# Repeating expert gates over 64 rows: by DMA through a DRAM scratch, or by selection matmuls

### What is the reference?

```python
def _L0_ffn_ref(features, ...):
    E, D, H, TOP_K = (6, 64, 64, 2)
    rh = relu(features @ router_w1 + router_b1)
    expert_logits = softmax(rh @ router_w2 + router_b2)
    top_w, top_i = top_k(expert_logits, TOP_K)
    routing_weights = softmax(top_w)
    h1 = relu(einsum('bsd,edh->bseh', features, expert_w1) + expert_b1)
    h2 = relu(einsum('bseh,ehf->bsef', h1, expert_w2) + expert_b2)
    expert_out = einsum('bsef,efo->bseo', h2, expert_w3) + expert_b3
    ...
    return sum(sel * routing_weights[..., None], axis=2)
```

### What does the change do?

The nine selection matmuls of a batch, their ring uses and the matrix `sel` are gone. The SyncE queue instead writes each chunk of `gT` (6 rows of 384 values) to a small DRAM tensor, waits until that has landed, and reads it back twice, each time repeated over 64 partitions, into `spread_gates[c]` in SBUF. This `spread` of a batch stands behind the output stores in SyncE's body, so ahead of the next body's load of the corner features. VectorE reads the repeated gates there. The product of chunk 0 moves from slots 5 and 6 into slot 6, its down projection from before to after slot 6 on TensorE, and its `finish` from slot 6 to slot 7. In the last bodies, which have no sampling, SyncE runs the same spreads between the stores.

```diff
-RING_USES += [("rest", "gate1", 2), ("rest", "down", 1)]
+RING_USES += [("rest", "down", 1)]
...
-RING_USES += [("rest", "gate2", m) for m in range(PAIRS)] + [("rest", "down", 2)]
+RING_USES += [("rest", "down", 2)]
...
-RING_USES += [("experts", "gate0", m) for m in range(PAIRS)] + [("experts", "down", 0)]
-RING_USES += [("nobody", "skipped", 0)]
+RING_USES += [("experts", "down", 0)]
...
-RING_USES += [("experts", "gate1", m) for m in range(PAIRS - 1)]
...
+        spread_gates = [sb(f"spread_gates{c}", [P, PAIRS, CW]) for c in range(CHUNKS)]
...
+            def spread(f):
+                for c in range(CHUNKS):
+                    sp.wait_ge(gT_ready, f * CHUNKS + c + 1)
+                    at = slice(c * CW, (c + 1) * CW)
+                    sp.dma_start(gate_rows[:, at], gT[0:EXPERTS, at]).then_inc(rows_out, 16)
+                    sp.wait_ge(rows_out, 16 * (f * CHUNKS + c + 1))
+                    for half in range(2):
+                        rows = gate_rows[half::2, at].unsqueeze(0).to_broadcast([CH, PAIRS, CW])
+                        sp.dma_start(spread_gates[c][half * CH:(half + 1) * CH], rows).then_inc(spread_in[c], 16)
...
                 if not isinstance(b, int) or b >= 3:
                     store(b - 3)
+                if active("experts", b):
+                    spread(b - 2)
...
-            def spread_gates(b, f, c, pairs):
-
-                pe.wait_ge(gT_ready, f * CHUNKS + c + 1)
-                for m in pairs:
-                    use = (f"gate{c}", m)
-                    ring_free(b, *use)
-                    nc.tensor.matmul(ring[:, bank(*use), 0:CW], sel[:, m, :], gT[:, c * CW:(c + 1) * CW],
-                                     start=True, stop=True).then_inc(full_of(*use), 1)
...
-                pe.wait_ge(read_of(f"gate{c}", PAIRS - 1), reads(f, f"gate{c}", PAIRS - 1))
+                pe.wait_ge(gated, (f * CHUNKS + c + 1) * PAIRS)
...
             def move_gates(f, c):
                 act.wait_ge(gates_turned, f * CHUNKS + c + 1)
+                if due(f):
+                    act.wait_ge(gated, PAIRS * ((f - 1) * CHUNKS + c + 1))
...
             def gate_units(f, c, pairs):
+                dve.wait_ge(spread_in[c], 32 * (f + 1))
+                last = ("down", (c - 1) % CHUNKS)
+                if due(f if c == 0 else f + 1):
+                    dve.wait_ge(full_of(*last), fulls(f - 1 if c == 0 else f, *last))
                 for m in pairs:
-                    use = (f"gate{c}", m)
-                    dve.wait_ge(full_of(*use), fulls(f, *use))
                     unit = (f"up{c}", PAIRS + m)
                     dve.wait_ge(read_of(*unit), reads(f, *unit))
-                    V.tensor_tensor(a3[:, m, :], ring[:, bank(*use), 0:CW], a2[:, m, :], ALU.mult).then_inc(read_of(*use), 1)
+                    V.tensor_tensor(a3[:, m, :], spread_gates[c][:, m, :], a2[:, m, :], ALU.mult).then_inc(gated, 1)
                     yield
```

More of the change, by code:

```diff
@@ L130, in build @@
           lnb_in, wo2_in, bo2_in, a_in, h0_in, bst_in, cst_in, mt_in, rw1_in, rb1_in, rw2_in,
-          w1_in, b1_in, w2_in, b2_in, w3_in, b3_in, sel_in, out):
+          w1_in, b1_in, w2_in, b2_in, w3_in, b3_in, out):
     with ExitStack() as ctx:
@@ L167, in build @@
         b3 = sb("b3", [P, NW])
-        sel = sb("sel", [P, PAIRS, P])
         SAMPLING_CONSTS = [(corner_w, wtab), (wqo, wqo_in), (bo1, bo1_in), (lng, lng_in), (lnb, lnb_in),
@@ L173, in build @@
                   (mt, mt_in), (rw1, rw1_in), (rb1, rb1_in), (rw2, rw2_in), (w1, w1_in), (b1, b1_in),
-                  (w2, w2_in), (b2, b2_in), (w3, w3_in), (b3, b3_in), (sel, sel_in)]
+                  (w2, w2_in), (b2, b2_in), (w3, w3_in), (b3, b3_in)]
         qc = sb("qc", [P, 2, QUERIES])
@@ L321, in build @@
         gT_ready = sem("gT_ready")
+        spread_in = [sem(f"spread_in{c}") for c in range(CHUNKS)]
+        rows_out = sem("rows_out")
+        gated = sem("gated")
         out_done = [sem(f"out_done{k}") for k in range(CHUNKS)]
+        gate_rows = nc.dram_tensor("gate_rows", [EXPERTS, PADW], F32).ap()
         block = ctx.enter_context(nc.Block())
@@ L381, in body @@
                     store(b - 3)
+                if active("experts", b):
+                    spread(b - 2)
             def tail():
-                for f in range(BATCH - 3, BATCH):
-                    store(f)
+                for b in range(BATCH, BATCH + LAG["rest"]):
+                    store(b - 3)
+                    if active("experts", b):
+                        spread(b - 2)
                 for c in range(CHUNKS):
@@ L611, in before @@
                         experts_up(b, g, 2, 0)
-                        spread_gates(b, g, 1, (2,))
                     if nxt:
@@ L643, in before @@
                         turn_gates(f, 1)
-                        spread_gates(b, f, 0, (0, 1))
                 if t == 6:
@@ L647, in before @@
                         mix(b, s, 1, (2,), nxt, E)
-                    if E:
-                        experts_down(b, f, 0)
                 if t == 7:
@@ L669, in after @@
                             router_hidden(b, f, c)
-                    if R:
-                        spread_gates(b, g, 2, (0, 1))
                 if t == 2:
@@ L674, in after @@
                         turn_x2(b, s, 1, nxt)
-                    if R:
-                        spread_gates(b, g, 2, (2,))
                     if M:
@@ L695, in after @@
                         turn_gates(f, 2)
-                        spread_gates(b, f, 0, (2,))
                     if M:
                         mix(b, s, 1, (0, 1), nxt, E)
-                if t == 6 and M:
-                    mix(b, s, 2, (0, 1), nxt, E)
+                if t == 6:
+                    if M:
+                        mix(b, s, 2, (0, 1), nxt, E)
+                    if E:
+                        experts_down(b, f, 0)
                 if t == 7 and E:
                     experts_up(b, f, 1, 1, (2,))
-                    spread_gates(b, f, 1, (0, 1))
             def start():
@@ L1368, in slot_chains @@
                      [norm1_stats(b, par, (0, 1, 2))] * S,
-                     [gate_units(f, 0, (0, 1))] * E + [run(add_mixed(s, 1 - par, 0), norm2_stats(s, 1 - par, chunk(0)))] * M),
-                    ([gate_units(f, 0, (2,))] * E,
-                     [],
+                     [run(add_mixed(s, 1 - par, 0), norm2_stats(s, 1 - par, chunk(0)))] * M),
+                    ([],
+                     [gate_units(f, 0, (0, 1, 2))] * E,
                      [norm1_stats(b, par, (3, 4, 5))] * S,
-                     [run(add_mixed(s, 1 - par, 1), norm2_stats(s, 1 - par, chunk(1)))] * M + [finish(f, par, 0)] * E),
+                     [run(add_mixed(s, 1 - par, 1), norm2_stats(s, 1 - par, chunk(1)))] * M),
                     ([weight_corners(b + 2)] * nxt2,
-                     [],
+                     [finish(f, par, 0)] * E,
                      [norm1_stats(b, par, (6,))] * S,
@@ L1458, in _constants @@
     reftab = np.broadcast_to(pix, (TILES, P, HEADS, 2)).reshape(TILES, P, OFFSETS).transpose(1, 0, 2)
-    sel = np.zeros((P, PAIRS, P), np.float32)
-    for e in range(EXPERTS):
-        sel[e, e // 2, (e % 2) * CH:(e % 2 + 1) * CH] = 1.0
     return {
@@ L1466, in _constants @@
         "rank_in": np.broadcast_to(np.arange(EXPERTS, 0, -1, dtype=np.float32), (P, EXPERTS)),
-        "sel_in": sel,
     }
```

### Where does the old version spend its time?

The page is one execution under the profiler, slowest core; times in us unless marked ns, Lnnn a source line. Parts: engine busy times, 40 slices in busy tenths (PEclk is TensorE's granted clock), DMA queues, the critical chain, the costliest instruction groups (busy, mean ns, idle before and its releaser), DMA issues.

```text
span 1604.5 us, 30809 instructions
## 1 busy us (share of the span) xinstructions
PE 1424.4 (89%) x9696; PEld 1177.9 (73%) x9696; DVE 1216.6 (76%) x3810; ACT 731.8 (46%) x1937; POOL 1058.3 (66%) x1036
## 2 busy tenths in 40 slices
PE   2465688999999999999999999999999999999897
PEld 1455676878878787878778787878778786877564
DVE  3276878878888878888798878878798878877422
ACT  0213335464544536454544536354544536463532
POOL 2777777776767777676767777776767777770000
PEclk9877799999999999999999999999999999999999
DMA  4343434334343334333333334343333333330000
GB/s 128 101 128 99 128 100 129 99 105 123 100 124 103 121 98 133 88 109 118 103 118 102 118 102 132 86 112 114 103 118 102 121 100 103 96 110 17 6 7 8
DMA packets 75343, 160.82 MB, mean 100 GB/s; under 512 B 38688, under 2 KB 40224, under 8 KB 72992
## 3 DMA queue, kind: packets, MB, share of 16 engines
q0 software_dynamic: 49152, 134.28, 28.6%
q1 hardware_dynamic: 26016, 24.39, 5.0%
HBM read 154.09 MB, written 4.51 MB: 99 GB/s over the span
## 4 chain that ended last, share of the span: by engine, by line
PE 48%; POOL 21%; issue 14%; DVE 12%; ACT 2%; DMA 1%; DVEq 0%; SPq 0%; POOLq 0%; ACTq 0%
POOL G L412 21%; PE kv L475 8%; PE tbank L463 6%; PE ring L588 5%; PE ring L579 4%; PE ring L600 4%; PE pA L438 3%; PE pA L530 3%; PE ring L575 2%; PE ring L549 2%; PE pB L530 2%; PE pB L557 2%; DVE av L1136 2%; DVE states L1207 1%; PE ring L509 1%
## 5 line engine op out<-in xcount | busy, mean ns | idle before, releaser
L412 POOL DMA_INDIRECT G<-in_fm_rows,idx x1024 | 1050.9, 1026 | 389.2 <-issue 306.2
L475 PE MATMUL kv<-wkv,sT 128*128 128x128 f32 x2048 | 278.3, 293 | 80.6 <-DVE prodv L1129 71.7
L475 PEld LDWEIGHTS kv<-wkv,sT 128*128 128x128 f32 x2048 | 261.1, 206 | 106.7 <-DVE prodv L1129 91.6
L1105 DVE TENSOR_TENSOR G<-G,w 128x1024 f32<-128x1024 f32 (+1 forms) x256 | 269.3, 1052 | 45.5 <-DMA G<-in_fm_rows,idx 45.5
L463 PE MATMUL tbank<-ident,G 128*128 128x128 f32 x2048 | 253.3, 279 | 17.4 <-ACT G L771 17.4
L463 PEld LDWEIGHTS tbank<-ident,G 128*128 128x128 f32 x2048 | 238.6, 146 | 30.9 <-ACT G L771 17.7
L771 ACT ACTIVATE G<-G,w 128x64 f32<-128x64 f32 x640 | 161.1, 335 | 193.6 <-DMA G<-in_fm_rows,idx 193.5
L825 ACT ACTIVATE a<-ring,b 128x384 f32<-128x384 f32 x288 | 165.9, 579 | 147.6 <-PE ring L579 101.9
L762 ACT ACTIVATE sT<-tbank 128x512 f32<-128x512 f32 x256 | 146.1, 589 | 131.5 <-PE tbank L463 130.6
L1312 DVE TENSOR_TENSOR a<-ring,a 128x384 f32<-128x384 f32 x144 | 79.3, 553 | 101.7 <-PE ring L588 101.3
L575 PE MATMUL ring<-X,w 128*128 128x384 f32 x288 | 115.0, 512 | 22.0 <-DVE fin L1322 8.1
(11 more groups left out here) (133 smaller groups left out, 1986.6 us busy)
## 6 DMA issues: line engine op xcount, KB each, us to landing
qc<-in_qcorn SPq DMA_DIRECT2D x16, 1024.0 KB, 5.4
G<-in_fm_rows,idx POOLq DMA_INDIRECT x1024
out<-fin SPq DMA_DIRECT2D x32, 96.0 KB
corner_w<-in_wtab SPq DMA_DIRECT2D x1, 1024.0 KB, 6.9
out<-fin SPq DMA_DIRECT2D x16, 64.0 KB
w<-in_w_in SPq DMA_DIRECT2D x2, 192.0 KB, 2.6
H<-in_txt SPq DMA_DIRECT2D x16, 19.2 KB
out<-fin SPq DMA_DIRECT2D x16, 19.2 KB
```

What stands on the lines that cost most here:

```text
L412: nc.gpsimd.indirect_dma_start(out=G[:, t, k * 4 * CH:(k + 1) * 4 * CH], out_offset=None, in_=fm_rows, in_offset=bass.IndirectOffsetOnAxis ...
L475: mm = nc.tensor.matmul(kv[:, k, :], sT[t % 2][:, k, :], wkv[:], start=True, stop=True)
L1105: V.tensor_tensor(view, view, w4[par][:, t, at:to].unsqueeze(2).to_broadcast([P, to - at, CH]), ALU.mult).then_inc(g_weighted, 1)
```

### How fast was the old version?

| what | value |
|---|---|
| time, median of 3 runs | 1609.45 us (1608.92 to 1614.27) |
| the profiled execution's own time, and its span | 1606.34 us, 1604.5 us |
| TensorE matmuls, busy | 1424.4 us, 89% of the span |
| VectorE, busy | 1216.6 us, 76% |
| GpSimd, busy | 1058.3 us, 66% |
| ScalarE, busy | 731.8 us, 46% |
| from 320 to 1420 us, busy in each 100 us: TensorE / VectorE / GpSimd | 95 to 97 / 82 to 86 / 70 to 75 us |
| from 1520 to the end (84.5 us): TensorE / VectorE / GpSimd | 71.38 / 21.21 / 0 us |
| granted TensorE clock, mean; and in each 100 us from 320 to 1420 us | 0.974; 1.00 |
| the 16 DMA engines, mean moved; busy in each 100 us from 320 to 1420 us | 100 GB/s; 35 to 41% |
| load of one batch's corner features (`qc`, 1024 KB), issue to landing | 5.4 us |

### What was predicted before the run?

The prediction took TensorE to bound the steady part, with GpSimd next; 3.5 us won in each of about 13 batches gave 1609 - 45 = 1564, rounded up to 1566 us, 8 times in 10 between 1540 and 1606.

### What happened to the run time?

The kernel now needs 5.2% more time.

The changed kernel takes 1696.95 us (median; 1694.83 to 1700.25) where the kernel before takes 1610.83 us in the same comparison: a ratio of 1.0522, with a 95% interval of 1.0502 to 1.0543. It is slower by 86 us.

What follows compares the result with a forecast made beforehand.

Steps and rivals of the forecast that it cites:

- the sum: Whole kernel: 1609 - 45 = 1564 us, with only the steady part's win counted, rounded up to 1566 us.
- the strongest way to the other side: SyncE's order: corner load behind the spreads, VectorE standing some 10 us at slot 7 each batch; slower had chance 0.13.
- for new waits: Whole kernel: the rounding up of the forecast from 1564 to 1566 us.
- The price of the other side: Steady part: late corner load costs 2.5 us a batch more than TensorE saves, giving about 1642 us; slower 0.13.
- The gain: Steady part: without the selection matmuls (7.5 us a batch), 3.5 us won in each of about 13 batches, 45 us.
- The floor of the prediction: Steady part: GpSimd's gathers with the time between them take 85.0 us a batch, so a batch cannot fall below about that.
- The tail: After the last gather: selection matmuls hold 15 us of 104, but DRAM round trips stand nearly bare; counted as no gain.

### Why was the prediction wrong?

**The main cause: the next corner load comes too late.** The change slowed the kernel because its spreads (the round trips of the gates through DRAM) stand ahead of the corner load (the next batch's corner features, 1 MB) in SyncE's list. SyncE must wait three times a batch for a write to DRAM to land (10.1 us a batch; 1.9, 5.3 and 4.2 us in one traced batch), and in that batch issues the load 15.6 us after the first write. It lands after VectorE has come to slot 7, the last of a loop body, and VectorE, which walks its list in order, stood 9.0 us a batch (108.3 us between 320 and 1420 us). With that one load issued ahead of the spreads and nothing else altered, the time fell from 1696.95 to 1607.77 us; in the kernel before, without any spread, holding the load back until the same point and behind 1 MB of other transfers raised the time from 1610.83 to 1740.44 us.

**The step that failed: this wait was set beside the sum, not in it.** The prediction named the mechanism, in the right slot and with nearly the right size, "some 10 us at the start of slot 7 in every batch", and then took it as the strongest way to the other side, with a chance of 0.13 for slower, while the sum got 2 us "for new waits". Nothing in the rows spoke for the load being in time: in the trace before, the load has 39 us from issue to use, and the change was seen to move its issue behind chunk 2's gates, one slot before the use. A wait that follows from the order of one engine's list is a term of the sum. That its size came out is partly luck: the 10 us were the time to move 1.8 MB, while in the traced batch 11.4 of the 15.6 us were waits for three 9 KB writes to be acknowledged, and the load then took 9.6 us in place of 5.4.

**The price of the other side was too low as well** (1642 us, measured 1697). It set 10 us of stall against 7.5 us of won TensorE time, 2.5 us more a batch. The stall was 9.0 us, but with the spread nothing was won against it (below): a batch took 89.8 us before, 89.9 us with the load ahead and 97.4 us as changed, 7.6 us more than before. The wait also spread: TensorE waited 50.5 us for the finish of chunk 0, which stands behind the corner features in VectorE's list, and the granted clock of the stretch fell from 1.00 to 0.95. In stretches of 5 us of the changed kernel (PE, PEld, DVE, ACT and POOL busy, granted clock, DMA share, GB/s) one sees where:

```profile
880.00:885.00 5.00, 4.95 (x45) 4.72 (x44) 5.00 (x13) 2.21 (x5) 3.79 (x4) 1.00 0.36 108
885.00:890.00 5.00, 4.26 (x39) 4.02 (x38) 2.23 (x9) 0.49 (x1) 3.79 (x4) 1.00 0.91 192
890.00:895.00 5.00, 3.21 (x29) 3.04 (x28) 3.50 (x8) 3.13 (x11) 4.08 (x4) 1.00 0.84 218
895.00:900.00 5.00, 4.35 (x24) 4.35 (x25) 3.60 (x13) 1.69 (x8) 3.78 (x5) 0.66 0.79 170
900.00:905.00 5.00, 5.00 (x47) 5.00 (x46) 0.00 (x0) 1.44 (x4) 3.79 (x5) 1.00 0.93 287
905.00:910.00 5.00, 4.10 (x33) 3.48 (x32) 2.56 (x5) 0.00 (x0) 3.78 (x5) 1.00 0.67 219
910.00:915.00 5.00, 2.24 (x8) 1.63 (x9) 5.00 (x12) 1.30 (x3) 4.04 (x4) 0.81 0.29 90
915.00:920.00 5.00, 5.00 (x33) 4.42 (x33) 4.23 (x23) 2.23 (x9) 3.82 (x4) 0.84 0.35 107
```

From 885 to 895 us TensorE had gaps (busy 4.26 and 3.21 us of 5) while the gathers came late beside the spreads' reads (DMA share 0.91 and 0.84), and the clock of the next 5 us is 0.66. It waited again behind VectorE's stall (busy 2.24 us of 5), and the clock is 0.81 and 0.84. A group of 16 projection matmuls took 3.42 us from 895.65 us on (granted clock 0.57 from 895.60 to 899.10 us, so mostly the lower level, 1.2 GHz) and 2.05 us from 883.41 us on, at 2.4 GHz (1.00). The Trainium skill, "TensorE: Matmul & The Clock Gate", section "HAM oscillation — how this bites in real kernels", describes a kernel whose TensorE waits for a DMA in each round of its loop and is throttled anew each time. Here the clock fell after waits, too, but TensorE's own (2.44 us before 895.65 and 2.57 us before 911.67) were for VectorE, which had waited for a DMA.

**The gain: 45 us forecast, 26 us there without the spread, 3 us left with it.** With the selection matmuls gone, the spread left out and the load ahead, the kernel took 1583.28 us, where the kernel before took 1609.48 us beside it. Of these 26 us 11 were won at the end, where none was counted, and some 15 in eleven batches of the steady part, where the 45 had been expected. The floor of the prediction was right: GpSimd's 64 gathers with their gaps took 85.8 us a batch there (85.0 forecast). But the batch was 88.4 us, not 85.8: 1.4 us shorter than the 89.8 us of the kernel before, in place of the 3.5 us forecast. TensorE was not the only limit; the gathers were another, and with one in eight left out the batch fell to 86.9 us and no further. TensorE's other work also grew, which the sum had at nothing: the granted clock of the stretch was 0.98 in place of 1.00, and the same 384 records of the query projection took 56.6 us in place of 46.1 (the kernel before, then the one without the spread):

```profile
L438 PE MATMUL pA<-wqo,qc 128*128 128x96 f32 x384 | 46.1, 274 | 0.0
L455 PE MATMUL pA<-wqo,qc 128*128 128x96 f32 x384 | 56.6, 312 | 0.0
```

VectorE's 59.6 us of waiting for the matmuls turned into other waits of the same stretch: 21.2 us for ScalarE's exponential of the offsets, which lies on the way to the next indices and was under 1.2 us before, 15.9 us for gathers (2.0 before) and 11.7 us for the mixer's products of chunk 1 (4.8 before).

**The traffic of the spread takes the rest.** With the spread and the load ahead the batch is 89.9 us, as long as before the change, and the kernel takes 1607.77 us (ratio to before 0.9979), 24.5 us more than without the spread: some 16 us in eleven batches, and 7.1 us at the end. VectorE waits only 0.6 us of the stretch for the repeated gates, but 53.3 us for gathers (15.9 without the spread, 2.0 before the change). The prediction had no term for this. The same traffic added to the kernel before cost nothing (ratio 1.0001): what the spread delays there was not what set the pace. That the gathers' delay is the step by which the batches lose their 16 us is what the waits suggest; it was not isolated. The Trainium skill, "DMA: Bandwidth & Descriptors", section "Issuing engines are not separate DMA queues", states that DMAs started by ScalarE, SyncE or GpSimd run on the same 16 DMA engines and interleave; VectorE's wait of 4.18 us for a gather (until 891.50 us of the changed kernel), with the spread's reads issued at 884.10 and 890.79 us, fits that.

**Put together**, 131 us lie between the 1566 us forecast and the 1697 us measured: 89 us are the late load, 24.5 us the spread, and 17 us the gain that the kernel without the spread falls short of the forecast.

**The tail was about right.** It was counted as no gain, the matmuls' 15 us there against the bare round trips. From the last gather to the end the kernel takes 157.6 us before, 153.6 us after the change, and 146.5 us without the spread: the matmuls were worth 11.1 us there, and the spread, with its bare round trips, gives 7.1 us of that back. From 1455 us to the end of the kernel with the load ahead VectorE waits 15.2 us for the repeated gates:

```profile
DVE a L1319 <- DMA spread_gates<-gate_rows: 15.2, 3, 8.3
```

**Chunk 0's later slot** was given no term and had none: without the spread the kernel took 1583.28 us with it and 1585.25 us in the old slots. In the changed kernel it put the `finish` of chunk 0 behind the late load; what that adds was not tried.

### What carries over to other kernels?

Work put into an engine's in-order list delays all that stands behind it: before adding waits to a queue that also prefetches, find the prefetch behind them and compare its time from issue to use with the new waits; if that margin goes, move the prefetch ahead, which here was worth 89 us of 1697. Count a stall of an engine that the others follow at about its full length, however idle that engine is on average (9.0 us of stall made a batch 7.5 us longer here, and 9.3 us made it 11.1 us longer in the kernel before), and a gain at no more than the next engine's margin allows, which here left 1.4 of 7.5 us. Where two engines are near their limits, traffic that was free while the one was busier can cost as much as its relief brought, here 24.5 us against 26.

### What did the runs show of the hardware?

- A 9 KB write to DRAM was acknowledged within 1.9 us when SyncE had issued nothing for 24 us, and within 5.3 and 4.2 us when it stood behind two reads of 288 KB each from the same issuing engine. The Trainium skill, "DMA: Bandwidth & Descriptors", section "Queues, rings and completion order", states that each DMA engine takes one queue's descriptors in ring order; the longer waits fit that.
- The 1 MB corner load, 5.4 us from issue to landing in the kernel before, took 8.7 us (median over the whole changed kernel) behind the spreads' reads.
- Ten points more of DMA share (0.47 in place of 0.37) did not lengthen the kernel before measurably (ratio 1.0001, 0.9983 to 1.0019), and its wait for gathers rose from 2.0 to 3.9 us of 1100.
